# Graph attention on one core: narrower row weights, a split copy of V, two swapped banks and a shorter warm-up in the set-up

### What is the reference?

```python
def _L0_gnn_ref(feats, adj_mat, fc_w, fc_b, q_w, q_b, k_w, k_b, fp_w, fp_b):   # HEADS = 8, DIM = 128, N = 512
    feat_proj = (feats @ fc_w + fc_b).reshape(bs, n, HEADS, dim).transpose(0, 2, 1, 3)
    q = feat_proj @ q_w + q_b
    k = feat_proj @ k_w + k_b
    logits = q + jnp.swapaxes(k, -1, -2)
    masked = logits + (1.0 - adj_mat[:, None]) * NEG
    masked = jax.nn.leaky_relu(masked, negative_slope=0.01)
    attn = jax.nn.softmax(masked, axis=-1)
    out = attn @ feat_proj
    out = out.transpose(0, 2, 1, 3).reshape(bs, n, HEADS * dim)
    out = out @ fp_w + fp_b + feats
    return jax.nn.sigmoid(out)
x = _layernorm(x + _L0_gnn_ref(x, adj, ...), axis=-1)      # x: (16, 512, 128), adj: (16, 512, 512), float32
```

### Which lines change?

The row weights use three columns of the constants, where 128 were streamed. The product for V of heads 2 and 3 goes to another bank of PSUM (the one of the odd projections), so that ScalarE copies heads 0 and 1 and VectorE copies heads 2 and 3. Projections 4 and 5 of the first graph swap their banks, with waits to match. The second of the two warm-up matmuls has 448 columns in place of 512.

```diff
@@ -36,7 +36,6 @@
     DIRECT = H - 2
     FIRST = 2
     EARLY = 2
-    WARM = 2
     assert P == D and B_ROW + H <= LANE and BATCHES % GROUP == 0
 
     ctx = ExitStack()
@@ -57,7 +56,6 @@
         mats_sb = sb("mats", [P, 2, P])
         fpb_row = sb("fpb_row", [P, D])
         qkk_w = small_sb[:, 0:3]
-        qkk_wide = small_sb[:, 0:P]
         fcb_cols = small_sb[:, 3:P + 3]
         qk_b = small_sb[:, P + 3:P + 5]
         row_scale = small_sb[:, P + 5:P + 6]
@@ -240,7 +238,15 @@
 
         def proj_out(b, u):
 
-            return ps_head[1][:, u - 2, :] if b == 0 and u in (2, 3) else ps_proj[u % 2][:]
+            if b == 0 and u in (2, 3):
+                return ps_head[1][:, u - 2, :]
+            return ps_proj[(u + (b == 0 and u in (4, 5))) % 2][:]
+
+        def folded_out(h):
+
+            if h in (2, 3):
+                return ps_proj[1][:, (h - 2) * D:(h - 1) * D]
+            return ps_head[0][:, h // HALF, (h % HALF) * D:(h % HALF + 1) * D]
 
         def row_weights_out(half):
 
@@ -355,7 +361,7 @@
             pool.wait_ge(s_fpb, 16)
             pool.wait_ge(s_bterm, 4)
             pool.tensor_tensor(bias_part[:, 0, :], bias_part[:, 0, :], fpb_row[:], ALU.add).then_inc(s_bterm, 1)
-            pool.wait_ge(s_v[0], 1)
+            pool.wait_ge(s_v[0], 2)
             pool.wait_ge(s_v[1], 1)
             pool.tensor_tensor(v_part[:], V[:, 0:HALF, :], V[:, HALF:H, :], ALU.add).then_inc(s_vsum, 1)
             pool.wait_ge(s_vsum, 1)
@@ -471,10 +477,10 @@
                 a.then_inc(s_res, 1)
 
             act.wait_ge(s_v_ps, 1)
-            act.activation(V[:, 0:HALF, :], ps_head[0][:, 0, :].rearrange("p (h d) -> p h d", h=HALF),
+            act.activation(V[:, 0:2, :], ps_head[0][:, 0, 0:2 * D].rearrange("p (h d) -> p h d", h=2),
                            ACT.Copy).then_inc(s_v[0], 1)
             exp_rows(0)
-            act.wait_ge(s_v_ps, 2)
+            act.wait_ge(s_v_ps, 3)
             act.activation(V[:, HALF:H, :], ps_head[0][:, 1, :].rearrange("p (h d) -> p h d", h=HALF),
                            ACT.Copy).then_inc(s_v[1], 1)
             act.wait_ge(s_cols0, 1)
@@ -537,17 +543,17 @@
 
             def warm_up():
                 pe.wait_ge(s_warm, 1)
-                for _ in range(WARM):
-                    pe.matmul(ps_misc[:], ones[:].broadcast_to([P, P]), ones[:].broadcast_to([P, N]), start=True, stop=True)
-
+                for width in (N, N - HALF * 16):
+                    pe.matmul(ps_misc[:, 0:width], ones[:].broadcast_to([P, P]), ones[:].broadcast_to([P, width]),
+                              start=True, stop=True)
 
             def row_weights(half):
                 if half == 0:
                     pe.wait_ge(s_small, 16)
                 pe.wait_ge(s_fc[half], 16)
                 for k in range(HALF):
-                    m = pe.matmul(row_weights_out(half)[:, P * k:P * (k + 1)], fcT_sb[:, HALF * half + k, :], qkk_wide,
-                                  start=True, stop=True)
+                    m = pe.matmul(row_weights_out(half)[:, P * k:P * k + 3], fcT_sb[:, HALF * half + k, :],
+                                  qkk_w, start=True, stop=True)
                 m.then_inc(s_qk_ps, 1)
 
             def row_constant():
@@ -557,10 +563,9 @@
                 pe.wait_ge(s_fp[half], 16)
                 for k in heads:
                     h = HALF * half + k
-                    m = pe.matmul(ps_head[0][:, half, k * D:(k + 1) * D], fcT_sb[:, h, :], fp_sb[:, h, :],
-                                  start=True, stop=True)
-                if heads.stop == HALF:
-                    m.then_inc(s_v_ps, 1)
+                    m = pe.matmul(folded_out(h), fcT_sb[:, h, :], fp_sb[:, h, :], start=True, stop=True)
+                    if h in (1, 3, H - 1):
+                        m.then_inc(s_v_ps, 1)
 
             def output_constant():
                 pe.wait_ge(s_bterm, 5)
@@ -617,16 +622,18 @@
                 n = UNITS * b + u
                 if b == 0:
                     if jc == 0:
-                        pe.wait_ge(s_v[half], 1)
+                        pe.wait_ge(s_v[half], 2 if half == 0 else 1)
                     if u == 0:
                         pe.wait_ge(s_xT0, 16)
                     if u == 2:
                         pe.wait_ge(s_wrows, 1)
                 if n == 4:
+                    pe.wait_ge(s_proj_a, units_by_scalar(0, 1))
+                if n == 5:
                     pe.wait_ge(s_proj_v, 2)
-                if n == 5:
-                    pe.wait_ge(s_proj_a, 1)
-                if n > 5:
+                if n in (6, 7):
+                    pe.wait_ge(s_proj_a, units_by_scalar(0, 5))
+                if n > 7:
                     pe.wait_ge(s_proj_a, n - 2)
                 pe.matmul(proj_out(b, u), xT_sb[(b // GROUP) % 2][:, b % GROUP, jc * P:(jc + 1) * P],
                           V[:, HALF * half:HALF * (half + 1), :], start=True, stop=True).then_inc(s_proj_ps, 1)
@@ -749,6 +756,9 @@
                 dve.wait_ge(s_small, 16)
                 dve.tensor_copy(c_parts[:, 2:4], qk_b)
                 for n in range(2):
+                    if n == 1:
+                        dve.wait_ge(s_v_ps, 2)
+                        dve.tensor_copy(V[:, 2:4, :], ps_proj[1][:, 0:2 * D].rearrange("p (h d) -> p h d", h=2)).then_inc(s_v[0], 1)
                     dve.wait_ge(s_qk_ps, n + 1)
                     c = dve.tensor_copy(w_rows[:, 0:B_ROW + H].rearrange("p (t h) -> p t h", t=3)[:, :, HALF * n:HALF * (n + 1)],
                                         row_weights_out(n).rearrange("p (h t) -> p t h", h=HALF)[:, 0:3, :])
```

### Where does the old version spend its time?

How to read it: one execution, slowest core, us unless ns; L and a number is a source line. 1 busy time by engine, 2 the same in 40 slices (tenths; PEclk the granted TensorE clock), 3 DMA queues, 4 the chain that set the end, 5 groups by cost and what they waited for, 6 DMA issues and landing times.

```text
span 594.0 us, 12204 instructions
## 1 busy us (share of the span) xinstructions
PE 586.3 (99%) x4460; PEld 517.3 (87%) x4460; DVE 536.0 (90%) x1206; ACT 324.4 (55%) x1141; POOL 64.0 (11%) x72
## 2 busy tenths in 40 slices
PE   9999999999999999999999999999999999999995
PEld 5798898889989989898998988898898898898995
DVE  1999999998989999898998989989899998989885
ACT  2755446467454646447655564645746464464623
POOL 2413020200202001020110202002020010100001
PEclk9999999999999999999999999999999999999998
DMA  7983134151363403334054343403426043050001
GB/s 201 309 207 111 25 55 161 34 146 68 57 231 55 160 20 70 127 72 161 18 105 180 55 160 53 155 26 54 161 49 182 20 74 122 19 161 1 19 2 35
DMA packets 34203, 58.20 MB, mean 98 GB/s; under 512 B 1744, under 2 KB 26720, under 8 KB 32096
## 3 DMA queue, kind: packets, MB, share of 16 engines
q1 hardware_dynamic: 24816, 47.58, 23.9%
q0 software_dynamic: 8896, 9.45, 10.2%
q10 hardware_dynamic: 432, 0.40, 0.2%
HBM read 60.56 MB, written 5.25 MB: 111 GB/s over the span
## 4 chain that ended last, share of the span: by engine, by line
PE 99%; DVE 0%; issue 0%; ACT 0%; POOL 0%; POOLq 0%; DVEq 0%
PE ps_head L636 77%; PE ps_proj L631 18%; PE ps_rows L585 1%; PE ps_misc L541 1%; PE ps_head L560 0%; PE ps_head L631 0%; PE ps_rows L549 0%; PE ps_misc L602 0%; PE ps_head L549 0%; PE ps_misc L612 0%; PE ps_rows L572 0%; PE ps_misc L572 0%; ACT result L526 0%; POOL rstd L392 0%; DVE acc L911 0%
## 5 line engine op out<-in xcount | busy, mean ns | idle before, releaser
L636 PEld LDWEIGHTS ps_head<-G,W 128*128 128x128 f32 x4096 | 476.7, 192 | 58.6 <-issue 57.3
L636 PE MATMUL ps_head<-G,W 128*128 128x129 f32 x4096 | 477.5, 275 | 0.0
L819 DVE SCALAR_TENSOR_TENSOR W<-C_bc,cols,adj 128x512 f32<-128x512 f32 x480 | 342.2, 775 | 0.0
L452 ACT ACTIVATE z<-ps_head,row_inv 128x128 f32<-128x128 f32 x504 | 144.0, 372 | 249.1 <-DVE row_inv L837 249.1
L442 ACT ACTIVATE G<-ps_proj,cols 128x128 f32<-128x128 f32 x480 | 138.4, 396 | 0.0
L631 PE MATMUL ps_proj<-V,xT 128*128 128x512 f32 x252 | 128.9, 596 | 0.1
L850 DVE TENSOR_TENSOR acc<-z,acc 128x512 f32<-128x512 f32 x109 | 74.5, 684 | 2.4 <-ACT z L452 2.4
L382 POOL TENSOR_TENSOR rstd<-var_eps,small 128x4 f32<-128x4 f32 x15 | 15.5, 1031 | 472.0 <-DVE var_eps L885 472.0
L631 PEld LDWEIGHTS ps_proj<-V,xT 128*128 128x128 f32 x252 | 38.5, 192 | 4.7 <-issue 4.7
L834 DVE TENSOR_SCALAR row_sum<-ps_head 128x4 f32<-128x4 f32 x126 | 19.6, 156 | 23.8 <-PE ps_head L636 23.8
L837 DVE RECIPROCAL row_inv<-row_sum 128x4 f32<-128x4 f32 x126 | 22.5, 178 | 4.3
(11 more groups left out here) (89 smaller groups left out, 111.7 us busy)
## 6 DMA issues: line engine op xcount, KB each, us to landing
C_bc<-rows_dram SPq DMA_DIRECT2D x15, 1536.0 KB, 8.6
adj<-in_adjT POOLq DMA_DIRECT2D x16, 512.0 KB, 5.8
C_bc<-rows_dram SPq DMA_DIRECT2D x16, 512.0 KB, 5.2
x_in<-in_x SPq DMA_DIRECT2D x16, 256.0 KB, 2.9
out<-result SPq DMA_DIRECT2D x15, 256.0 KB, 2.6
xT<-in_xT SPq DMA_DIRECT2D x3, 1024.0 KB, 11.1
rows_dram<-rows SPq DMA_DIRECT2D x4, 256.0 KB, 2.0
C_bc<-rows_dram SPq DMA_DIRECT2D x1, 1024.0 KB, 6.9
```

Source lines behind the costliest of these rows:

```text
L452: a = act.activation(z[h % 2][:, ic, :], head_out(n, slice(0, D))[:, ic // 2, ic % 2, :], ACT.Copy, scale=row_inv[h % 2][:, ic:ic + 1])
L636: return pe.matmul(sums, W[n % NP][:, jc, ic * P:(ic + 1) * P], G[(n // H) % 2][:, jc, n % H, :], start=jc == 0, stop=jc == NC - 1)
L819: dve.scalar_tensor_tensor(out=W[n % NP][:, jc, cols_at], in0=C[:, cols_at], scalar=t_cols[:, jc, h:h + 1], in1=adj[b % 3][:, jc, cols_at] ...
```

### What were the times without the change?

| | before |
|---|---|
| median of 3 runs | 596.34 us (595.52 to 596.41) |
| the profiled execution | 595.83 us |
| its span in the profile | 594.0 us |
| TensorE matmul busy | 586.3 us (99%) |
| TensorE weight loads busy | 517.3 us (87%) |
| VectorE busy | 536.0 us (90%) |
| ScalarE busy | 324.4 us (55%) |
| GpSimd busy | 64.0 us (11%) |
| chain that ended last | TensorE 99% of the span; heads (L636) 77%, projections (L631) 18% |

### What happened to the run time?

Change in run time: +0.36%.

The changed kernel took 597.29 us as the median of 22 executions, against 595.80 us for the kernel before, also 22: the ratio of the two is 1.0036, with a 95% interval of 1.0026 to 1.0045. It is slower, by 0.36%. The executions of the kernel before lie within 1.0 us (595.41 to 596.41 us). Those of the changed kernel fall into four groups: two at 595.20 and 595.29 us, ten from 596.73 to 597.35 us, seven from 598.85 to 599.19 us and three from 600.15 to 600.24 us.

The account below looks back on a forecast made before the run. TensorE was taken to bound the kernel, with 99% of the chain; about 0.2 us each from warm-up, row weights and bank swap, together 0.6 us off 596.34 us, gave 595.75 us, range 594.8 to 597.3 us.

Parts of the forecast that it names:

- TensorE bounds the set-up: Set-up: TensorE is the chain from its first warm-up pass on, so savings there reach the end almost whole.
- The sum of 0.6 us saved: Whole kernel: shorter warm-up, narrow row weights and bank swap together take 0.6 us off 596.34 us.
- the swapped banks: Projection 4, which starts after VectorE's copy and 0.23 us of idle time: the swap gives about 0.2 us.
- The price of a narrow pass: Row weights: 0.06 us a pass, from two passes of two columns taking 0.12 us, against 0.22 us for two wide.
- 0.4 us possible: Second row weights, 0.89 us before: at 0.06 us a pass this group could give 0.4 us.
- The 0.2 us that was counted in the end for both groups: Both groups of row weights: 0.2 us, as landing inputs and the row chain should keep most of the possible saving.
- the shortened warm-up saves 0.2 us: Warm-up: an eighth of two of four passes goes, about 0.2 us; constants land just before 4.24 us.
- a clock that rises a few microseconds later: Set-up: narrow passes and shorter warm-up give TensorE too little activity; time near 598.2 us, chance of slower 0.18.

### Why was the prediction wrong?

The prediction was 595.75 us, a small gain or none; the kernel became slower, at 597.29 us against 595.80 us. The main cause: the first group of row weights, cut to three columns, leaves TensorE's clock at its lower level for microseconds of the set-up, and a wide pass in that time takes twice as long (passes of 512 columns start 0.85 us apart in place of 0.43). The clock either fell back after an early rise, as traced, or, as inferred below, rose late. With that group alone put back to 128 columns the kernel took 595.33 us (595.12 to 595.97), with all else of the change in place; with only the narrow row weights added to the kernel before it took 599.36 us (597.34 to 599.59). With the second group alone put back the median stayed at 597.29 us, seven of twelve executions taking 597.26 us or more. In the profiled execution of the changed kernel the granted clock is 0.50 from 8 to 11 us, the first two projections take 3.32 us in place of 1.82 us and the eight passes behind them 1.14 us in place of 0.99 us. That is 1.65 us lost against 0.56 us gained, and it passes to the end: TensorE is in the chain to 98%, and the span grew by 1.1 us.

Point by point:

- That TensorE bounds the set-up and that a shift there reaches the end almost whole was right. The last 24 passes of the first head came 1.07 us later, and the span was 1.1 us longer.
- The sum of 0.6 us saved fits where the clock holds, but no run shows it clear of noise. In the profiled execution projections 0 and 1 began 0.36 us earlier (7.79 against 8.15 us) and the swapped banks gave 0.20 us, as forecast. The two best executions, 595.20 and 595.29 us, lie 0.5 to 0.6 us below the old median, but only 0.1 to 0.2 us below the old lowest time. With the first group wide, which keeps part of the saving, the kernel gained 0.05%, an amount that its interval (0.9986 to 1.0004) does not tell from nothing.
- The price of a narrow pass, 0.06 us at the high level, was too low. It was read off two passes that start almost together; in a row of eight narrow passes all but the first two start 0.11 us apart, as wide ones do, and a load of 128x128 weights goes with every pass at either width. The second group gave 0.10 us (0.79 against 0.89 us) where the forecast held 0.4 us possible. At the low level eight narrow passes took 1.50 us in an execution whose clock rose only near 10 us, and eight wide ones 1.67 us with both groups put back. The 0.2 us that was counted in the end for both groups is near these amounts all the same, by its cautious discount and not by its price.
- That the shortened warm-up saves 0.2 us was right at its place: the constants landed at 4.2 us in both kernels, and the first pass of the row weights started at 4.28 in place of 4.50 us.
- The step that failed is the clock. The sum has no term for it: it times everything behind the row weights as if the clock stood as in the kernel before. In the profiled execution that missing term is the 1.65 us above. The prediction did name a clock that rises a few microseconds later as the way to slower, put it near 598.2 us, and gave slower a chance of 0.18, but a loss was the likely case: 20 of 22 executions took 596.73 us or more, which is above every execution of the kernel before. The size was about right: executions with the fall took about 597 us, and the other groups lie near 599 and 600 us. The form was not the forecast one in the profiled execution: its clock rose early, by 4.6 us (near 6 us in the kernel before), and fell back at 8 us.
- It blamed the shorter warm-up beside the narrow passes. With the warm-up back at its full length the kernel took 597.10 us with the same spread, so that part has no visible share. The swap and the split copy have none either: with all row weights wide again and these left in, the kernel took 595.74 us (595.07 to 596.01).

What should have told it: the row weights were wide before although three of their 128 columns were used, and they fill the time in which the clock rises. In the kernel before, the passes of the first row weights go from 421 ns to 274 ns within that group. A saving in just that stretch changes the condition under which all that follows was timed. The Trainium skill, page "TensorE: Matmul & The Clock Gate", section "What's actually happening", says that the default state is throttled and that activity releases it; the shortening of the passes within the first group agrees. It also says there that the point of the rise varies from run to run; that agrees with the groups of times, and with the rise before 4.3 us in the profiled execution with the first group wide, where the row weights ran at 0.11 us a pass from their start, and near 6 us in that of the kernel before. The Trainium skill gives half a microsecond either way there; these two traces, of two kernels, lie further apart.

What stays open: the executions near 599 and 600 us of the changed kernel itself were not traced. That they are late rises is inferred. The ten executions near 597 us have a mean granted clock of 0.994, as the traced fall has, and nine of the ten near 599 and 600 us have 0.997 or 0.998, as in the kernel before, so that nothing in them speaks for a fall. A kernel with wide products added behind its narrow groups, which took 598.94 us, shows the rise near 10 us in its trace, at a mean clock of 0.997. The tenth, at 598.95 us, has 0.992, which no trace explains. Why narrow passes move the clock at all was not shown either.

### What carries over to other kernels?

Columns that nobody reads can still have work to do: before cutting them from the set-up, in the microseconds around the rise of TensorE's clock, compare the gain (here 0.1 to 0.2 us for eight passes) with what the passes behind cost at half the clock (here 1.5 us for two projections). Time such a change over many executions and look at the groups, since one execution at 595.2 us would have told of a gain and one at 600.2 us of a loss twice the mean one (4.4 us against 2.1 us, 0.36% of 595.8 us). If a saving is wanted there, try its parts one by one: the second group could be narrow without harm once the first was wide. That a group stands behind the rise is not enough to make it safe: with the full warm-up and narrow groups the clock was up before the first group began, at 4.3 us, and still fell near 7.3 us.

### What did the runs show of the hardware?

- The clock fell although TensorE was not idle for long. In the profiled execution of the changed kernel its only matmul wait between 1 and 8 us was 0.19 us for fp, and yet the granted clock went to 0.50 at 8 us. With the first group wide TensorE waited 0.14 us at the same place, and the clock held.
- The granted clock in the records does not show the low level at the start. It reads 1.00 from the first microsecond in every kernel here, while the warm-up passes of 512 columns start 0.85 us apart, as long as a pass at the low level later on (3.32 us for four), and passes of the same width take 0.46 us (1.82 us for four) at the high level. Early in a kernel the level is read from the time of a pass.
- A float32 pass of three columns is hardly shorter than one of 128. In a row of them passes start 0.11 us apart at the high level and 0.21 us apart at the low one, at either width, and a group of eight takes 0.79 against 0.89 us, or 1.50 against 1.67 us.
- Dense passes behind a narrow first group ended the fall of the clock and not the loss. With a filler of 500 columns behind both groups, 0.95 us each at the high level, the kernel took 598.80 us on ones, with executions up to 602.73 us, and 598.94 us on slices of fc; with the columns put back as products behind the first group alone it took 596.90 us, up to 601.85 us. None of these 29 executions has a mean granted clock below 0.996, where 11 of the changed kernel's 22 have 0.994 or less. Making the first group itself wide again gave 595.33 us.
